# A transformer layer on eight cores: the last FFN half in column pieces, x steps without the root, and ten filler matmuls near the start

## What was changed

Half 1's stages move into the strings as letter `z`, so that steps of half 0 (`f`) can stand between them. On TensorE the down projection of half 0 comes after half 1's attention product and 26 fillers (34 before); `p` is split in two parts of four heads, one on each side of the last turning of sums. `centre_x` takes only the mean off x, and the block steps are computed from the centred x; the normalised x is written after the steps. For half 1, gate, tanh and opening run in two column pieces, scaling and rounding in two, quantising, turning, copying and the down product in three. `WARM_BETWEEN` goes from 0 to 10: fillers between the second and third groups of joined heads.

```diff
-..."wwuwww...wwwwwwwwpuf"                                   # TENSOR
+..."wwuwww...wwwwwwwwpupzfzzzzz"
-..."llrllllff"                                              # VECTOR
+..."llrllllzzzzzfzzzzfzzzz"
-..."ttuuff"                                                 # SCALAR
+..."ttuufzzzzfzzz"
-STAGES = ["attend", "stats_x", "root_x", "norm_x", "most_x", "scale_x", ...
+STAGES = ["attend", "stats_x", "root_x", "centre_x", "norm_x", "scale_x", ...
+        gate_bank = [[f_bank], [s_bank[0], u_bank[1]]]
+        hqt_bank = [[f_bank], [t_bank[1], u_bank[0], s_bank[1]]]
+        GATE_PIECES = [[(0, I)], [(0, I // 2), (I // 2, I)]]
+        HID_PIECES = [[(0, I)], [(0, I // 2), (I // 2, I)]]
+        TURN_HID = [[(0, I)], [(0, P), (P, 2 * P), (2 * P, I)]]
...
+        def centre_x(v, f):
+            v.wait_ge(var_rd[0], f + 1)
+            v.tensor_scalar(xa[:, f, :], att_bank[f][:, 0:C], mv[:, f, 0:1], None, ALU.subtract).then_inc(chain, 1)
+            links[0] += 1
+            v.wait_ge(std_rd[0], f + 1)
+            v.tensor_scalar(least[:, f:f + 1], std[:, f:f + 1], 1e-12 * (1.0 + 2.0 ** -22), None, ALU.mult).then_inc(chain, 1)
+            v.wait_ge(chain, links[0])
+            v.tensor_reduce(xmost[:, f, :], blocks(xa[:, f, :]), AX.X, ALU.max, apply_absolute_value=True).then_inc(chain, 1)
...
         def norm_x(v, f):
-            link(v, norm(v, f, 2 * f + 1, xb[:, f, :], att_bank[f][:, 0:C]))
+            most, inverse = xmost[:, f, :], xinv[:, f, :]
+            v.tensor_scalar(inverse, most, (1.0 + 2.0 ** -22) / 6.0, least[:, f:f + 1], ALU.mult, ALU.max).then_inc(chain, 1)
+            v.reciprocal(rstd[:, f:f + 1], std[:, f:f + 1]).then_inc(chain, 1)
+            v.wait_ge(chain, links[0] + 1)
+            v.reciprocal(inverse, inverse).then_inc(chain, 1)
...
+            v.tensor_scalar(most, most, rstd[:, f:f + 1], None, ALU.mult).then_inc(chain, 1)
...
         def round_x(v, f):
...
             v.tensor_tensor(blocks(xq4[:, f, :]), blocks(xa[:, f, :]), wide(xscale[:, f, :], C), ALU.mult).then_inc(xq_rd, 1)
+            v.tensor_scalar(xb[:, f, :], att_bank[f][:, 0:C], mv[:, f, 0:1], rstd[:, f:f + 1], ALU.subtract, ALU.mult).then_inc(xn_rd, 1)
...
         def silu(act, f):
-            act.wait_ge(gate_ps, f + 1)
-            act.activation(hid[:, f, :], gate_bank[f][:, 0:I], ACT.Tanh, scale=0.5).then_inc(silu_rd, 1)
+            for k, (bank, (a, b)) in enumerate(zip(gate_bank[f], GATE_PIECES[f])):
+                act.wait_ge(gate_ps, first_of(GATE_PIECES, f) + k + 1)
+                act.activation(hid[:, f, a:b], bank[:, 0:b - a], ACT.Tanh, scale=0.5).then_inc(silu_rd, 1)
...
         def fp4_hid(v, f):
-            v.tensor_tensor(blocks(hq4[:, f, :]), blocks(ha[:, f, :]), wide(hscale[:, f, :], I), ALU.mult).then_inc(hq_rd, 1)
+            for a, b in TURN_HID[f]:
+                few = hscale[:, f, a // BLOCK:b // BLOCK]
+                v.tensor_tensor(blocks(hq4[:, f, a:b]), blocks(ha[:, f, a:b]), wide(few, b - a), ALU.mult).then_inc(hq_rd, 1)
...
-        WARM_AFTER = {"attend": 34, "up": 38}
-        WARM_START, WARM_BETWEEN, X_TOP_AFTER = 22, 0, 1
+        WARM_AFTER = {"attend": 26, "up": 38}
+        WARM_START, WARM_BETWEEN, X_TOP_AFTER = 22, 10, 1
```

More of the change, by code:

```diff
@@ L126 @@
     "wwswwswswwwsswwwsuwwwwwswswuwwwwwssuwsswswwswswskwsskwssssksuwwswwwswwswuwwwwwwswfsswwwwwwsusswwwwww"
-    "wwuwwwsswswswwwwsswsfwuwfwswwwwswfsswwwwuwswwwwwwtwwwtwwtwwuwwwwtwwwwftwwwwwwwuuwwwwwwwwpuf"
+    "wwuwwwsswswswwwwsswsfwuwfwswwwwswfsswwwwuwswwwwwwtwwwtwwtwwuwwwwtwwwwftwwwwwwwuuwwwwwwwwpupzfzzzzz"
 )
@@ L130 @@
     "gcdccgbcgccdcgbbcllcgcblccccblrglclbclclcbccrblclrcccrbqcbqcccblcrcqbcqcllcbcqcbccrccbqcrcqbqccqclbc"
-    "lbccqccbrcrcccbccccbcbcclllbcbccrfcbfccrlfrfclbccbcrcfbcccblrccfbcfccbfrcfllbllffllrllllff"
+    "lbccqccbrcrcccbccccbcbcclllbcbccrfcbfccrlfrfclbccbcrcfbcccblrccfbcfccbfrcfllbllffllrllllzzzzzfzzzzfz"
+    "zzz"
 )
 SCALAR = (
-    "xgggegttegetetgtethtetvheutvteehehvueuemeuheheueuehehuvkekeeukheheuefehuehfeuefefehuheutftetuttuuff"
+    "xgggegttegetetgtethtetvheutvteehehvueuemeuheheueuehehuvkekeeukheheuefehuehfeuefefehuheutftetuttuufzz"
+    "zzfzzz"
 )
@@ L158 @@
 W_STEPS = ["most", "inverse", "over 0", "over 1", "add 0", "add 1", "subtract 0", "subtract 1", "quant 0", "quant 1"]
-STAGES = ["attend", "stats_x", "root_x", "norm_x", "most_x", "scale_x", "magic_x", "round_x", "turn_x", "keep_x", "gate",
+STAGES = ["attend", "stats_x", "root_x", "centre_x", "norm_x", "scale_x", "magic_x", "round_x", "turn_x", "keep_x", "gate",
           "silu", "open", "up", "gated", "most_hid", "scale_hid", "magic_hid", "round_hid", "fp4_hid", "turn_hid", "keep_hid",
@@ L221, in layer @@
         bn, mv = sb("bn", [P, 4, 6]), sb("mv", [P, 4, 2])
-        std, rstd = sb("std", [P, 4]), sb("rstd", [P, 4])
+        std, rstd, least = sb("std", [P, 4]), sb("rstd", [P, 4]), sb("least", [P, 2])
         eps, scrap = sb("eps", [P, 1]), sb("scrap", [P, 2])
@@ L257, in layer @@
         xb_ready = sem("xb_ready")
-        att_ps, var_rd, std_rd, zn_rd = (sem(n) for n in ("att_ps", "var_rd", "std_rd", "zn_rd"))
+        att_ps, xn_rd, zn_rd = (sem(n) for n in ("att_ps", "xn_rd", "zn_rd"))
+        var_rd, std_rd = ([sem(f"{w}_{of}") for of in ("x", "z")] for w in ("var", "std"))
         xa_rd, x_abs, ha_rd, h_abs = (sem(n) for n in ("xa_rd", "x_abs", "ha_rd", "h_abs"))
@@ L279, in layer @@
         att_bank = [f_bank, s_bank[0]]
-        xqt_bank, gate_bank, up_bank, hqt_bank, z_bank = (
-            [f_bank, b] for b in (s_bank[1], s_bank[0], s_bank[2], t_bank[1], t_bank[0]))
+        xqt_bank, up_bank, z_bank = ([f_bank, b] for b in (s_bank[1], s_bank[2], t_bank[0]))
+        gate_bank = [[f_bank], [s_bank[0], u_bank[1]]]
[3 more added lines that the diff above has]
+        TURN_HID = [[(0, I)], [(0, P), (P, 2 * P), (2 * P, I)]]
         XT_PIECES = 4
@@ L607, in weights_magic, with attend_first @@
             act.activation(wmagic[:], wraw[:], ACT.Abs, scale=2.0 ** 22).then_inc(w_magic, 1)
[L610 to L616, removed]
-            out = att_bank[f][:, 0:C]
-            pe.matmul(out, id32[:], xb[:, f, :], start=True, stop=False)
-            pe.wait_ge(t_read, USE_NO["sums", (f + 1) * NJ // 2 - 2] + 1)
-            for h in range(HPG):
+        def attend_first(pe, f, part):
+            out = att_bank[f][:, 0:C]
+            if part == 0:
+                if f == 0:
+                    pe.wait_ge(wt_rd, 3)
+                else:
+                    pe.wait_ge(s_copied, EVACS[-1])
+                pe.wait_ge(xb_ready, 1)
+                pe.matmul(out, id32[:], xb[:, f, :], start=True, stop=False)
+                pe.wait_ge(t_read, USE_NO["sums", (f + 1) * NJ // 2 - 2] + 1)
+            for h in range(HPG // 2 * part, HPG // 2 * part + HPG // 2):
                 pe.matmul(out, summed[:, f, h, :], wvp[:, h, :], start=False, stop=False)
@@ L625, in attend @@
             if f == 0:
-                attend_first(pe, 0)
+                attend_first(pe, 0, 0)
+                attend_first(pe, 0, 1)
             out = att_bank[f][:, 0:C]
@@ L634, in stats @@
             link(v, v.bn_stats(bn[:, b, :], src))
-            v.bn_aggr(mv[:, b, :], bn[:, b, :]).then_inc(var_rd, 1)
+            v.bn_aggr(mv[:, b, :], bn[:, b, :]).then_inc(var_rd[b // 2], 1)
         def stats_x(v, f):
@@ L643, in stats_z, with root @@
             stats(v, z_bank[f][:, 0:C], 2 + f)
[L645 to L654, removed]
-        def norm_x(v, f):
-            link(v, norm(v, f, 2 * f + 1, xb[:, f, :], att_bank[f][:, 0:C]))
+        def root(act, b):
+            act.wait_ge(var_rd[b // 2], b % 2 + 1)
+            act.activation(std[:, b:b + 1], mv[:, b, 1:2], ACT.Sqrt, bias=eps[:]).then_inc(std_rd[b // 2], 1)
@@ new lines, in centre_x @@
+        def centre_x(v, f):
[6 more added lines that the diff above has]
+            v.tensor_reduce(xmost[:, f, :], blocks(xa[:, f, :]), AX.X, ALU.max, apply_absolute_value=True).then_inc(chain, 1)
+            links[0] += 2
+            v.wait_ge(chain, links[0])
@@ new lines, in norm_x @@
+        def norm_x(v, f):
+            most, inverse = xmost[:, f, :], xinv[:, f, :]
[3 more added lines that the diff above has]
+            v.reciprocal(inverse, inverse).then_inc(chain, 1)
+            links[0] += 3
+            v.wait_ge(chain, links[0] - 1)
+            v.tensor_scalar(most, most, rstd[:, f:f + 1], None, ALU.mult).then_inc(chain, 1)
+            links[0] += 1
+            v.wait_ge(chain, links[0] - 1)
@@ L660, in norm_z @@
         def norm_z(v, f):
-            norm(v, 2 + f, 2 * f + 2, y[:, f, :], z_bank[f][:, 0:C]).then_inc(zn_rd, 1)
+            v.wait_ge(std_rd[1], f + 1)
+            link(v, v.reciprocal(rstd[:, 2 + f:3 + f], std[:, 2 + f:3 + f]))
+            v.tensor_scalar(y[:, f, :], z_bank[f][:, 0:C], mv[:, 2 + f, 0:1], rstd[:, 2 + f:3 + f], ALU.subtract, ALU.mult).then_inc(zn_rd, 1)
         def fp4_most(v, a, most, inverse, scale):
```

(104 more changed lines are left out.)

## What the kernel has to compute

```python
x = layernorm(x + attention(x))        # T=2048, C=128, 16 heads of 64, causal, relative bias, Wp and bp
x = layernorm(x + ffn(x))

def fp4_quant_dequant(x):              # blocks of 16 along the last dim
    scale = max(max|block| / 6, 1e-12)
    return nearest_on_fp4_grid(block / scale) * scale

def ffn(x):                            # I = 352; every operand through fp4_quant_dequant
    h = silu(q(x) @ q(w_gate).T) * (q(x) @ q(w_up).T)
    return q(h) @ q(w_down).T
```

## The kernel as it stood

| | us |
|---|---|
| median of 3 runs (lowest to highest) | 162.13 (161.89 to 162.5) |
| profiled execution, its own time | 160.25 |
| its span, slowest core (core 2) | 158.5 |
| spans of cores 0 to 7 | 155.5, 157.4, 158.5, 156.0, 156.0, 157.5, 156.1, 157.1 |
| mean granted TensorE clock of cores 0 to 7 | 0.994, 0.991, 0.973, 0.991, 0.994, 0.973, 0.983, 0.981 |
| busy on core 2: TensorE, VectorE, ScalarE, GpSimd | 148.3, 117.2, 100.6, 81.2 |

### Its profile

The page is one execution under the profiler, slowest core; times in us unless marked ns, Lnnn a source line. Parts: engine busy times, 40 slices in busy tenths (PEclk is TensorE's granted clock), DMA queues, the critical chain, the costliest instruction groups (busy, mean ns, idle before and its releaser), DMA issues.

```text
span 158.5 us, 3860 instructions; the slowest of 8 cores (155.5 to 158.5 us)
## 1 busy us (share of the span) xinstructions
PE 148.3 (94%) x1476; PEld 117.9 (74%) x1476; DVE 117.2 (74%) x434; ACT 100.6 (63%) x172; POOL 81.2 (51%) x62
## 2 busy tenths in 40 slices
PE   6979969999999999999999999999999999998961
PEld 4769825778777768778867689878777998996750
DVE  0557799999869998989898946388968883156642
ACT  3134454898994966975398689795778863425420
POOL 2002050000499898999989889998696900000000
PEclk9975899999999999999999999999999999999997
DMA  3981879400087999689949989799969992000000
GB/s 121 221 230 36 266 150 160 172 1 4 0 143 145 184 213 171 129 155 180 180 84 180 212 159 176 152 213 162 187 123 187 213 104 49 6 17 0 4 0 19
DMA packets 64492, 20.23 MB, mean 128 GB/s; under 512 B 61991, under 2 KB 63064, under 8 KB 64472
## 3 DMA queue, kind: packets, MB, share of 16 engines
q1 hardware_dynamic: 64240, 19.87, 65.8%
q10 hardware_dynamic: 232, 0.10, 0.3%
HBM read 4.29 MB, written 0.14 MB: 28 GB/s over the span
## 4 chain that ended last, share of the span: by engine, by line
PE 66%; DVE 12%; DMA 8%; ACT 6%; POOL 2%; issue 2%; POOLq 1%; SPq 1%; ACTq 0%; DVEq 0%
PE unit_sums L472 15%; PE scores L315 8%; PE scores L317 7%; PE scores L316 7%; PE unit_sums L475 7%; DMA row_parts<-in_wkt 4%; DMA key_parts<-row_parts 3%; DVE probs L339 3%; PE feed_forward L519 3%; PE turned_rows L432 2%; POOL row_parts L398 2%; PE feed_forward L936 2%; PE turned_rows L496 2%; ACT probs L360 2%; ACT g_parts L867 1%
## 5 line engine op out<-in xcount | busy, mean ns | idle before, releaser
L398 POOL TENSOR_TENSOR row_parts<-probs,row_parts 128x768 f16<-128x768 f32 (+1 forms) x39 | 62.4, 1621 | 24.2 <-ACT row_parts L377 23.6
L472 PE MATMUL unit_sums<-x_key_parts,key_parts 128*128 128x128 f16 x544 | 53.9, 219 | 0.3 <-DMA key_parts<-row_parts 0.3
L360 ACT ACTIVATE probs<-probs,minus_max,scales 128x1024 f32<-128x1024 f32 (+15 forms) x32 | 41.3, 1291 | 15.3 <-DVE minus_max L354 15.1
L472 PEld LDWEIGHTS unit_sums<-x_key_parts,key_parts 128*128 128x128 f16 x544 | 43.4, 98 | 5.6 <-DMA key_parts<-row_parts 0.6
L339 DVE TENSOR_SCALAR_CACHE_REDUCE probs<-scores 128x512 f32<-128x512 f32 (+6 forms) x78 | 42.3, 554 | 5.4 <-PE scores L317 4.7
L475 PE MATMUL unit_sums<-x_key_parts,key_parts 128*128 128x128 f16 x272 | 36.1, 219 | 0.0
L315 PE MATMUL scores<-x_channel_parts,g_parts 128*128 128x512 f16 (+3 forms) x80 | 27.8, 348 | 1.9 <-DVE g_parts L1037 1.4
L475 PEld LDWEIGHTS unit_sums<-x_key_parts,key_parts 128*128 128x128 f16 x272 | 26.6, 98 | 2.3 <-issue 0.2
L316 PE MATMUL scores<-x_channel_parts,g_parts 128*128 128x512 f16 (+3 forms) x80 | 27.8, 347 | 0.0
L317 PE MATMUL scores<-x_channel_parts,g_parts 128*128 128x512 f16 (+3 forms) x80 | 27.6, 347 | 0.0
L377 ACT ACTIVATE row_parts<-probs 128x1280 f16<-128x1280 f32 (+13 forms) x14 | 15.5, 1109 | 0.3
(11 more groups left out here) (171 smaller groups left out, 215.7 us busy)
## 6 DMA issues: line engine op xcount, KB each, us to landing
key_parts<-in_xt SPq DMA_DIRECT2D x4, 256.0 KB, 8.4
w_ffn<-in_wffn SPq DMA_DIRECT2D x1, 560.0 KB, 4.9
row_parts<-in_wqt SPq DMA_DIRECT2D x2, 256.0 KB, 4.4
row_parts<-in_wkt SPq DMA_DIRECT2D x2, 256.0 KB, 5.9
wv_t<-in_wvt SPq DMA_DIRECT2D x1, 512.0 KB, 5.4
wp_then_hidden<-in_wp SPq DMA_DIRECT2D x1, 512.0 KB, 6.1
key_parts<-row_parts SPq DMA_TRANSPOSE x26, 4.7
band<-bias_lines SPq DMA_DIRECT2D x2, 72.0 KB
```

Source lines behind the costliest of these rows:

```text
L360: act.activation(p, p, ACT.Exp, bias=nbias[:, unit:unit + 1], scale=e_scale, accum_out=sums[:, unit:unit + 1]).then_inc(exp_done, 1)
L398: pool.tensor_tensor(rows16[d % RRING][:, 1, a:b], probs[q % PRING][:, a:b], rows16[d % RRING][:, 0, a:b], ALU.subtract).then_inc(lo_done, 1)
L472: last = pe.matmul(out, own, xk16[:, 0, j, :], start=part == place == j == 0, stop=part == 1 and place > 0 and j == ORDER[s])
```

## Timing with the edit

Slower: a run takes 1.1% more time than it did.

| | before | changed |
|---|---|---|
| median of 20 runs each, us (lowest to highest) | 161.88 (159.06 to 162.5) | 162.25 (160.62 to 162.91) |
| ratio, 95% interval | | 1.0113 (1.0074 to 1.0153) |
| profiled execution, its own time, us | 160.25 | 162.52 |
| span of the slowest core, us | 158.5 (core 2) | 160.7 (core 6) |
| spans of the other cores, us | 155.5 to 157.5 | 154.5 to 157.8 |

The kernel did not become faster: by the medians of all twenty executions it is 0.2% slower, by the ratio 1.1%, and both lie within 2%. The ratio is taken without executions counted as slow, and it comes out when the kernel before keeps only its five fastest of twenty (median 160.46 us), so it lies further from 1 than that of the two medians. In the profiled executions the fastest cores became faster (155.5 to 154.5 us), the slowest one slower: what was lost is not lost on every core.

What follows compares the result with a forecast made beforehand. After the last weighted sums one dependent chain was taken to set the end on every core, so a removed step comes back whole. 162.13 - 2.0 (tail) - 0.5 (start) = 159.6 us, range 158.3 to 161.0.

Steps and rivals of the forecast that it cites:

- The tail: Dependent chain after the last weighted sums, attention product to final norm: four terms give about 2.2 us, 2.0 counted.
- down projection of half 0 out of the way: First half's down projection leaves its place ahead of the second half's attention product: 0.89 us back.
- x steps without the root, less a wait for TensorE: x no longer waits for the root, a short operation replaces it: 0.35 us back, less 0.2 us lost on TensorE.
- gate, tanh and opening in two pieces: First tanh covers the second gate product, and half of the 0.47 us tanh and of the opening overlap: 0.35 us.
- scaling in pieces, with half 0's norm ahead of the rounding: First half's final norm ahead of the rounding on VectorE eats the gain of scaling in column pieces: 0.1 us lost.
- rounding, quantising, turning, down product in pieces: Last quantisation, turn, copy and down product in three pieces, so only the last piece's way counts: about 0.9 us less.
- a queue of x behind the fillers and the moved projection: 26 fillers and the moved projection fill TensorE behind the attention product while x's turn is ready sooner: 0.2 us lost.
- The start: Ten fillers in core 2's wait for the second half of the weights: slowest core gains 1.0 to 1.7, 0.5 us counted.
- hold up early cores: At the start, cores whose weights come early are held up by the ten fillers, by as much as 1.1 us.
- the price: Ten fillers at the start were taken at 113 ns each, from 38 that take 4.31 us.
- the place: Core 2 idles 0.96 us for the second half of the weights, then runs at half clock; ten fillers fill that gap.
- The strongest way to the other side: Start fillers at low clock hold up every core by 2.3 us, tail gain halved to 1.0: 163.4 us; slower 0.03.

## Afterwards

### Why the prediction was wrong

The prediction was 159.6 us, 2.5 us faster; the medians went from 161.88 to 162.25 us. The main cause: the ten filler matmuls between the second and third groups of joined heads cost the slowest core 2.25 us of its chain, since that core ran them at half clock, and this took back all that the new tail gave (1.5 us timed). Alone in the old kernel they made it slower by 1.5% (164.36 us against 161.6); with them taken out of the changed kernel it took 160.12 us against 161.6, 0.8% faster.

**The tail, forecast at 2.0 us back: right in mechanism, and low in size by about a fifth within the tail (2.45 us).** From half 1's attention product to the last write of y, the slowest core took 19.98 us before and 17.53 after, and every other core the same within 0.02 us. Term by term, the old slowest core against the new:

| stretch | forecast | measured |
|---|---|---|
| down projection of half 0 out of the way | 0.89 | 0.90 (5.17 to 4.27) |
| x steps without the root, less a wait for TensorE | 0.15 | 0.43 (4.02 to 3.59) |
| gate, tanh and opening in two pieces | 0.35 | 0.32 (2.64 to 2.32) |
| scaling in pieces, with half 0's norm ahead of the rounding | -0.1 | 0.14 (2.81 to 2.67) |
| rounding, quantising, turning, down product in pieces | 0.9 | 0.66 (3.85 to 3.19) |
| sum | 2.2 | 2.45 |

The largest miss is the second row. The prediction took 0.2 us off for a queue of x behind the fillers and the moved projection, and this came to nothing: they left TensorE when x was ready to be turned. VectorE still waits for the root, but takes the mean off x in the same 0.3 us. A small new wait came instead: a table load of ScalarE held x's magnitude step 0.2 us. Some of the gain went before the tail began. From the first score product to that attention product the core with the shortest stretch took 115.06 us with the old FFN steps and 115.63 with the new. In the changed kernel the last transposing transfer is issued 106.08 us after the first score product (105.75 before, on core 4), and on the changed kernel's core 6 TensorE waits for it (timeline):

```profile
136.94 0.23 PE L479 MATMUL unit_sums<-x_key_parts,key_parts 128*128 128x128 f16 x1 [0.38 <-DMA key_parts<-row_parts]
```

Half 0 uses the new x steps in the midst of the attention work, and there the write of the normalised x (L721) now stands on VectorE ahead of a score unit's maximum:

```profile
117.36 0.29 DVE L720 TENSOR_TENSOR x_fp<-x_steps,x_scale 128x128 f32<-128x128 f32 x1
117.57 0.41 DVE L721 TENSOR_SCALAR x_own<-feed_forward,mv,rstd 128x128 f32<-128x128 f32 x1
117.89 0.14 DVE L359 TENSOR_REDUCE row_top<-chunk_max 128x1 f32<-128x2 f32 x1
```

From the x quantisation's start to that maximum's it was 0.21 us before and is 0.53 now. That this is the reason was read from the two traces and not tried. So 1.9 us net in the profile, and 1.5 us timed.

**The start, forecast at 0.5 us back: the step that failed.** The prediction said that the ten would fill the 0.96 us for which the slowest core (2) waited between the two halves of the weights, at 113 ns each, keep the clock up, and hold up early cores by 1.1 us at most. In place of 0.5 us back they cost 2.1 us: the changed kernel took 162.25 us with them and 160.12 without. Three things in it were wrong.

First, the price. 113 ns was read from fillers late in the kernel, at full clock. The same trace had 22 of them at the very start of core 2 in 4.87 us, 0.22 us each. Between the heads they took 0.23 us each on the core that decided.

Second, the place. On the core that the prediction read, products at half clock did follow the gap between the two halves of the weights, but on the slowest core of each later profile with 22 fillers at the start half clock came ahead of it. On the changed kernel's slowest core TensorE idled 2.48 us for the first half, and the granted clock was 0.50 from 8 to 20 us; the ten came after that fall, ahead of weights that had already landed. With 38 fillers in place of 22 at the very start, which closes the earlier wait and lasts until the clock is up, the same ten ran in 1.27 us and the kernel took 158.08 us. There, taking the ten out gave only 0.7 us more (157.39). The Trainium skill, "TensorE: Matmul & The Clock Gate", section "HAM oscillation — how this bites in real kernels", describes work that starts at the low clock because the engine had waited for a DMA; the trace agrees, with those 2.48 us and 0.50.

Third, the core. The forecast came from one execution of 160.25 us, when the median stood at 162.13; its slowest core had its first weights product at 6.11 us. In the profiled executions of the three other kernels with 22 fillers at the start (changed, without the ten, old with the ten) the slowest core's came at 7.11 to 7.86 us. In the changed kernel's twenty executions the slowest core took 158.8 to 161.1 us and the fastest 153.6 to 154.5, so one slow core is the rule; in thirteen further executions of the kernel before, the slowest span had a median of 159.8 us, not 158.5. Late weights alone do not make a core slow: in the changed kernel's profile they came at 7.67 us on core 1, which ran at full clock and took 154.5 us, and at 7.59 us on core 6, which ran at half clock and took 160.7. Early cores, which the prediction feared for, lost nothing with 22 fillers at the start: they wait for the scale of x anyway (1.58 us on core 3), and in the old kernel the early cores took 155.5 to 156.0 us with the ten and 155.5 to 156.1 without.

**The strongest way to the other side** was, in the prediction, fillers that run at the low clock for 2.3 us together with a tail gain halved to 1.0 us, which gave 163.4 us. The fillers' part came, with the size right on the slowest core (2.25 us); the halved tail did not. With the whole tail gain of 2.0 us the same sum gives 162.4 us, beside a measured 162.25. It was wrong to tie the two together and to leave "same" 5% and "slower" 3%: the half clock was in the rows quoted.

### What to carry to other kernels

A filler matmul is free only where its engine would wait in any case, on every core and in every execution; elsewhere it is work in the queue, and at half clock twice the work. Put fillers ahead of the first wait, so that the clock is up when the work comes, not behind it: with the new tail, 38 at the start and none between the heads gave 2.4%, 22 and none 0.8%. On eight cores read the slowest core of a typical execution, and check the profiled run's time against the median before costing anything from its start.

### What the runs showed of the hardware that was not expected

The granted clock in the profile's rows can read 1.00 on a core that is running at half rate. Core 5 of the old kernel with the ten has this in its windows (stretch, us, PE busy, granted clock, DMA, GB/s):

```profile
8.00:12.00 4.00, 4.00 (x22) 1.00 0.92 337
12.00:16.00 4.00, 4.00 (x21) 1.00 0.08 24
```

and here 16 matmuls (from 7.11 us) took 3.06 us and the ten 2.32, as on the changed kernel's core 6, whose clock read 0.50. The last 15 of its 22 fillers at the very start had also taken 0.23 us each; the reading that the clock never rose there, and that only a fall is recorded, fits this. Durations of a known matmul are the surer reading. The Trainium skill, "TensorE: Matmul & The Clock Gate", section "What's actually happening", says that the throttled state is the default and that activity releases it. This core agrees with the first, by its fillers of 0.23 us; of the second it shows a rise only at about 20.5 us, after work without a gap from 7.11 us (1.91 us for eight x products before, 1.06 after).

The length of a wait alone does not tell at which clock the work behind it runs. Core 1 of the changed kernel waited 1.60 us for its first weights and then ran at full clock, though its 22 fillers ahead of the wait had taken 4.87 us, 0.22 us each:

```profile
7.67 1.68 PE L526 MATMUL scores<-row_parts 64*128 64x128 f32 x16 [1.60 <-DMA row_parts<-in_wkt]
```

In the old kernel with the ten, core 5 waited 1.05 us and core 7 waited 1.07 us, both after 22 fillers in 4.88 us; the 16 matmuls behind the wait took 3.06 us on core 5 and 1.68 on core 7. And in the kernel with 38 at the start and none between, a wait of 0.94 us on core 6 was followed by half rate. What decides between the two stays open.
